# Output projection, second layer and gate with each image row as a 64-wide operand

### What does this kernel compute?

```python
x = x + _L0_conv_ref(_ln_c(x), w_qkv, pos_emb, w_out, b_out)   # roll, qkv, softmax(q k^T + pos + mask) v, w_out, roll back
t = _to_tokens(x)
t = t + _L0_ffn_ref(_ln_t(t), gate_w, gate_b, w1, b1, w2, b2)
...
scores = jnp.einsum('bsd,de->bse', x, gate_w) + gate_b
probs = jax.nn.softmax(scores, axis=-1)                         # top 2 kept and rescaled
h = jax.nn.gelu(jnp.einsum('bsd,edh->ebsh', x, w1) + b1[:, None, None, :], approximate=False)
y = jnp.einsum('ebsh,ehd->ebsd', h, w2) + b2[:, None, None, :]
out = jnp.einsum('bse,ebsd->bsd', masked, y)
```

### What was edited?

Each image row now begins a half of the partitions: row 2t at partition 0 and row 2t+1 at partition 64 of tile t, with 8 partitions unused in each half. All token-on-partition tiles grow from 112 to 128 partitions, the DMAs write the second row at partition 64, and the transposes take 128 (last tile 64) partitions instead of 112 (56). In the output projection, the gate and the second layer each tile's stationary operand is split in two slices of 64 columns, one per image row, written to output partitions 0 to 63 and 64 to 127 in turn; the last tile has one slice. The copies out of the transposes skip the unused columns.

```diff
-TP = 2 * SIDE
 TILES = 4
-TPAD = TP * TILES
+TPAD = 2 * SIDE * TILES
...
+            def halves(t):
+
+                return [(odd, (2 * t + odd) * SIDE) for odd in range(2) if 2 * t + odd < WS]
+
             def transpose_tiles(u, name, src, order):
                 ps = take(u, name)
                 for t in range(TILES):
-                    p = TP if t < TILES - 1 else SIDE
-                    ins = nc.tensor.transpose(ps[0:C, t * TP:t * TP + p], src[0:p, t, :], order[0:p, 0:p])
+                    p = 2 * SLOT if t < TILES - 1 else SLOT
+                    ins = nc.tensor.transpose(ps[0:C, t * 2 * SLOT:t * 2 * SLOT + p], src[0:p, t, :],
+                                              order[0:p, 0:p])
...
                     for c in range(CHUNKS):
-                        ins = nc.tensor.matmul(ps[0:TP, t * C:(t + 1) * C], oT[:, c, t * TP:(t + 1) * TP],
-                                               wo[:, c, :], start=(c == 0), stop=(c == CHUNKS - 1))
+                        for odd, at in halves(t):
+                            ins = nc.tensor.matmul(ps[SLOT * odd:SLOT * odd + SLOT, t * C:(t + 1) * C],
+                                                   oT[:, c, at:at + SLOT], wo[:, c, :],
+                                                   start=(c == 0), stop=(c == CHUNKS - 1))
...
                 for t in range(TILES):
-                    ins = product(ps[0:TP, t * E:(t + 1) * E], lambda n: tT[n][:, t * TP:(t + 1) * TP],
-                                  lambda n: gw_hl[n][:, :])
+                    for n, (w, x) in enumerate(((0, 0), (0, 1), (1, 0))):
+                        for odd, at in halves(t):
+                            ins = nc.tensor.matmul(ps[SLOT * odd:SLOT * odd + SLOT, t * E:(t + 1) * E],
+                                                   tT[x][:, at:at + SLOT], gw_hl[w][:, :],
+                                                   start=n == 0, stop=n == 2)
...
                     for j in range(EC):
-                        ins = nc.tensor.matmul(ps_h[0:TP, t * C:(t + 1) * C],
-                                               hT[:, e * EC + j, t * TP:(t + 1) * TP], w2s[:, e * EC + j, :],
-                                               start=(j == 0), stop=(j == EC - 1))
+                        for odd, at in halves(t):
+                            ins = nc.tensor.matmul(ps_h[SLOT * odd:SLOT * odd + SLOT, t * C:(t + 1) * C],
+                                                   hT[:, e * EC + j, at:at + SLOT], w2s[:, e * EC + j, :],
+                                                   start=(j == 0), stop=(j == EC - 1))
...
         def rolled_view(ps):
 
-            return ps[0:C, 0:T].rearrange("p (r w e) -> p w r e", w=NW, e=WS)
+            return token_rows(ps)[:, :, :].rearrange("p r (w e) -> p w r e", w=NW)
+
+        def token_rows(ps):
+
+            return ps[0:C, 0:WS * SLOT].rearrange("p (r s) -> p r s", s=SLOT)[:, :, 0:SIDE]
```

More of the change, by code:

```diff
@@ L157, in metaformer_block @@
         score_scale = sb("score_scale", [128, 1])
[L158 to L161, removed]
+        b2s = sb("b2s", [128, E, C])
+        bos = sb("bos", [128, C])
+        tris = sb("tris", [128, TILES, E, E])
+        scratch = sb("scratch", [128, 1])
         ident = sb("ident", [128, 128])
-        rolls = sb("rolls", [TP, TP])
+        rolls = sb("rolls", [128, 128])
         mirrored = sb("mirrored", [N, N])
@@ L168, in metaformer_block @@
         bias = sb("bias", [128, 4, N])
[L169 to L182, removed]
+        minus_half = sb("minus_half", [128, TILES])
+        eps = sb("eps", [128, 2, TILES])
+        waited = sb("waited", [128, 1])
+        x_in = sb("x_in", [128, TILES, C])
+        xr = sb("xr", [128, TILES, C])
+        xb = sb("xb", [128, TILES, C])
+        x1 = sb("x1", [128, TILES, C])
+        st1, st2 = sb("st1", [128, TILES, 6]), sb("st2", [128, TILES, 6])
+        mv1, mv2 = sb("mv1", [128, TILES, 2]), sb("mv2", [128, TILES, 2])
+        ve1, ve2 = sb("ve1", [128, TILES]), sb("ve2", [128, TILES])
+        rs1, rs2 = sb("rs1", [128, TILES]), sb("rs2", [128, TILES])
+        xhat = sb("xhat", [128, TILES, C])
         xT = [sb(f"xT_{n}", [C, TW], F16) for n in ("high", "low")]
@@ L191, in metaformer_block @@
         oT = sb("oT", [128, CHUNKS, TPAD])
-        that = sb("that", [TP, TILES, C])
+        that = sb("that", [128, TILES, C])
         tT = [sb(f"tT_{n}", [C + 1, TPAD], F16) for n in ("high", "low")]
         hT = sb("hT", [128, UP, TPAD])
[L195 to L204, removed]
+        gmax, gsum, ginv = sb("gmax", [128, TILES]), sb("gsum", [128, TILES]), sb("ginv", [128, TILES])
+        gex, gp = sb("gex", [128, TILES, E]), sb("gp", [128, TILES, E])
+        above, equal = sb("above", [128, TILES, E, E]), sb("equal", [128, TILES, E, E])
+        rank, kept = sb("rank", [128, TILES, E]), sb("kept", [128, TILES, E])
+        ksum, kinv = sb("ksum", [128, TILES]), sb("kinv", [128, TILES])
+        gate = sb("gate", [128, TILES, E])
+        yb = [sb(f"yb{n}", [128, TILES, C]) for n in range(2)]
+        biased = sb("biased", [128, TILES, C])
+        weighted = sb("weighted", [128, TILES, C])
+        acc = sb("acc", [128, TILES, C])
         mm = [ctx.enter_context(nc.psum_tensor(f"mm{n}", [128, 512], F32)) for n in range(6)]
@@ L297, in pieces @@
             def pieces(tile, a, b):
-                return ((tile[0:SIDE, 0:2, :], a[:, 0:4:2, :]), (tile[SIDE:TP, 0:2, :], a[:, 1:4:2, :]),
-                        (tile[0:SIDE, 2:4, :], b[:, 0:3:2, :]), (tile[SIDE:TP, 2, :], b[:, 1, :]))
+                return ((tile[0:SIDE, 0:2, :], a[:, 0:4:2, :]), (tile[SLOT:SLOT + SIDE, 0:2, :], a[:, 1:4:2, :]),
+                        (tile[0:SIDE, 2:4, :], b[:, 0:3:2, :]), (tile[SLOT:SLOT + SIDE, 2, :], b[:, 1, :]))
             def spread_keys():
@@ L589, in rolled_view, with tT_view @@
         def rolled_view(ps):
-            return ps[0:C, 0:T].rearrange("p (r w e) -> p w r e", w=NW, e=WS)
+            return token_rows(ps)[:, :, :].rearrange("p r (w e) -> p w r e", w=NW)
+        def token_rows(ps):
+            return ps[0:C, 0:WS * SLOT].rearrange("p (r s) -> p r s", s=SLOT)[:, :, 0:SIDE]
+        def tT_view(half):
+            return tT[half][0:C, 0:T].rearrange("p (r s) -> p r s", s=SIDE)
         def xT_view(half):
@@ L603, in _ @@
                              (gws[C:C + 1, :], gate_b.rearrange("(o e) -> o e", o=1)),
-                             (b2s[:], b2.rearrange("(o e) c -> o e c", o=1).broadcast_to([TP, E, C])),
-                             (bos[:], b_out.rearrange("(o c) -> o c", o=1).broadcast_to([TP, C])),
-                             (tris[:], tri.rearrange("(o t) e f -> o t e f", o=1).broadcast_to([TP, TILES, E, E]))):
+                             (b2s[:], b2.rearrange("(o e) c -> o e c", o=1).broadcast_to([128, E, C])),
+                             (bos[:], b_out.rearrange("(o c) -> o c", o=1).broadcast_to([128, C])),
+                             (tris[:], tri.rearrange("(o t) e f -> o t e f", o=1).broadcast_to([128, TILES, E, E]))):
                 act.dma_start(dst, src).then_inc(weights_in, 16)
@@ L649, in gate_exponentials @@
                 copied(act, u, "gate")
-                nc.scalar.activation(gex[:, :, :], gex[:, :, :], ACT.Exp, scale=drop[0:TP, 2:3]).then_inc(gate_exp, 1)
+                nc.scalar.activation(gex[:, :, :], gex[:, :, :], ACT.Exp, scale=drop[0:128, 2:3]).then_inc(gate_exp, 1)
             def down_copy(s, e):
@@ L659, in down_copy @@
                     act.wait_ge(biased_done, s * E)
-                copy(yb[e % 2][:, :, :], ps_h[0:TP, 0:TILES * C].rearrange(
+                copy(yb[e % 2][:, :, :], ps_h[0:128, 0:TILES * C].rearrange(
                     "p (t c) -> p t c", c=C)).then_inc(yb_done, 1)
@@ L664, in tT_copy @@
                 ps = full(u, "T2")
-                copy(tT[0][0:C, 0:T], ps[0:C, 0:T]).then_inc(tT_high, 1)
+                copy(tT_view(0), token_rows(ps)).then_inc(tT_high, 1)
             def gelus(u, ns):
@@ L807, in residual @@
                     dve.wait_ge(seeded, i)
-                nc.vector.tensor_tensor(x1[:, :, :], mm[u.bank("y")][0:TP, 0:TILES * C].rearrange(
+                nc.vector.tensor_tensor(x1[:, :, :], mm[u.bank("y")][0:128, 0:TILES * C].rearrange(
                     "p (t c) -> p t c", c=C), xb[:, :, :], ALU.add).then_inc(mm_read[u.bank("y")], 1)
@@ L813, in gate_logits @@
                 dve.wait_ge(mm_filled[u.bank("gate")], u.earlier("gate") + 1)
-                raw = mm[u.bank("gate")][0:TP, 0:TILES * E].rearrange("p (t e) -> p t e", e=E)
+                raw = mm[u.bank("gate")][0:128, 0:TILES * E].rearrange("p (t e) -> p t e", e=E)
                 nc.vector.tensor_reduce(gmax[:, :], raw, AX.X, ALU.max).then_inc(gate_step, 1)
@@ L828, in tT_low @@
             def tT_low(u, s):
-                low_halves(u, "T2", tT[1][0:C, 0:T], mm[u.bank("T2")][0:C, 0:T], tT[0][0:C, 0:T], tT_high, s)
```

(17 more changed lines are left out.)

### Where does the old version spend its time?

One profiled execution on the slowest core, in us unless ns is written; L12 is line 12 of the kernel. 1 busy time (PEld: TensorE's weight loads), 2 busy tenths in 40 slices (PEclk: granted clock), 3 DMA queues, 4 the chain that ended last, 5 costly groups with the idle time before them and its releaser, 6 DMA issues.

```text
span 4914.5 us, 143904 instructions
## 1 busy us (share of the span) xinstructions
PE 4780.7 (97%) x52484; PEld 3679.9 (75%) x52484; DVE 3711.6 (76%) x9895; ACT 3019.0 (61%) x6016; POOL 2085.3 (42%) x2444
## 2 busy tenths in 40 slices
PE   6999999999999999999999999999999999999998
PEld 4777777777777777777777777777777777777776
DVE  7777777777777777777777777777777777777775
ACT  4666666666666666666656666666666666666665
POOL 2444444444444444444444444444444444444444
PEclk9999999999999999999999999999999999999999
DMA  2111111111111111111111111111111111111110
GB/s 45 31 27 27 27 31 27 27 27 31 27 27 27 28 30 27 27 26 31 26 28 26 32 26 28 26 32 26 27 27 31 27 27 27 31 27 27 27 30 14
DMA packets 233620, 137.59 MB, mean 28 GB/s; under 512 B 183595, under 2 KB 233499, under 8 KB 233596
## 3 DMA queue, kind: packets, MB, share of 16 engines
q1 hardware_dynamic: 230744, 135.68, 11.7%
q10 hardware_dynamic: 2852, 1.58, 0.1%
HBM read 40.80 MB, written 19.27 MB: 12 GB/s over the span
## 4 chain that ended last, share of the span: by engine, by line
PE 53%; ACT 22%; DVE 19%; issue 4%; ACTq 1%; DMA 0%; DVEq 0%; SPq 0%; POOL 0%; POOLq 0%
PE mm L378 16%; PE mm L477 13%; PE ps_s L415 9%; ACT vd L614 9%; DVE that L750 7%; ACT hT L670 7%; PE mm L442 6%; DVE rowsum L783 4%; PE mm L426 3%; ACT prob L639 3%; DVE prob L787 3%; PE mm L385 3%; ACT L639 3%; DVE st L741 2%; PE mm L400 2%
## 5 line engine op out<-in xcount | busy, mean ns | idle before, releaser
L477 PE MATMUL mm<-w2s,hT 128*112 128x96 f32 x12288 | 1298.2, 262 | 2.8 <-ACT yb L614 2.7
L477 PEld LDWEIGHTS mm<-w2s,hT 128*112 128x112 f32 x12288 | 1258.1, 178 | 48.1 <-issue 39.3
L670 ACT ACTIVATE hT<-mm,drop 128x392 f32<-128x392 f32 x1536 | 824.7, 587 | 188.6 <-PE mm L378 177.5
L980 POOL TENSOR_TENSOR ve<-mv,eps 112x4 f32<-112x4 f32 x256 | 51.6, 202 | 2011.8 <-DVE mv L745 2011.5
L991 POOL TENSOR_TENSOR biased<-yb,b2s 112x384 f32<-112x384 f32 x512 | 546.9, 1068 | 696.7 <-ACT yb L614 696.7
L766 DVE SCALAR_TENSOR_TENSOR prob<-ps_s,score_scale,bias 128x392 f32<-128x392 f32 (+1 forms) x1024 | 488.2, 518 | 376.7 <-PE ps_s L415 369.8
L614 ACT ACTIVATE probT<-mm 128x392 f32<-128x392 f32 (+1 forms) x1024 | 369.4, 413 | 595.9 <-PE mm L426 595.9
L614 ACT ACTIVATE yb<-mm 112x384 f32<-112x384 f32 x512 | 251.0, 490 | 771.0 <-PE mm L477 771.0
L415 PE MATMUL ps_s<-kd,q 128*64 128x196 f32 x6144 | 623.7, 336 | 12.7 <-DVE prob L766 2.6
L378 PE MATMUL mm<-tT_high,w_high 97*128 97x392 f16 x1536 | 516.2, 336 | 43.6 <-ACT vd L614 41.9
L1001 POOL TENSOR_TENSOR acc<-acc,weighted 112x384 f32<-112x384 f32 x512 | 511.6, 999 | 40.2
(11 more groups left out here) (124 smaller groups left out, 8402.2 us busy)
## 6 DMA issues: line engine op xcount, KB each, us to landing
kd<-k SPq DMA_DIRECT2D x512, 147.0 KB, 2.9
x_in<-in_x SPq DMA_DIRECT2D x384, 42.0 KB
xr<-in_x SPq DMA_DIRECT2D x384, 42.0 KB
out<-acc SPq DMA_DIRECT2D x384, 42.0 KB
x_in<-in_x SPq DMA_DIRECT2D x128, 21.0 KB
xr<-in_x SPq DMA_DIRECT2D x128, 21.0 KB
out<-acc SPq DMA_DIRECT2D x128, 21.0 KB
w1s<-in_w ACTq DMA_DIRECT2D x1, 576.0 KB
```

The source lines that it names most:

```text
L477: ins = nc.tensor.matmul(ps_h[0:TP, t * C:(t + 1) * C], hT[:, e * EC + j, t * TP:(t + 1) * TP], w2s[:, e * EC + j, :], start=(j == 0), sto ...
L670: done(u, f"up{n}", nc.scalar.activation(hT[:, n, 0:T], ps[:, 0:T], ACT.Gelu, scale=drop[:, 1:2]))
```

### What were the times without the change?

| | before |
|---|---|
| time, median of 3 (lowest to highest) | 4919.78 us (4918.16 to 4922.51) |
| the profiled execution: its own time, its span | 4916.26 us, 4914.5 us |
| TensorE matmul busy | 4780.7 us, 97% |
| TensorE weight load busy | 3679.9 us, 75% |
| VectorE, ScalarE, GpSimd busy | 76%, 61%, 42% |
| granted TensorE clock over the span | 0.999 |
| second layer, line 477 | 12288 instructions, busy 1298.2 us |
| output projection, line 451 | 3072 instructions, busy 321.4 us |
| chain of waits: TensorE, ScalarE, VectorE | 53%, 22%, 19% of the span |

### What happened to the run time?

The kernel now needs 0.69% more time.

| | before | after |
|---|---|---|
| time, median of 4 runs each (lowest to highest) | 4921.15 us (4918.16 to 4924.93) | 4955.17 us (4953.55 to 4957.99) |
| ratio to before, 95% interval | | 1.0069 (1.0052 to 1.0087) |
| span of the profiled execution | 4914.5 us | 4951.8 us |
| TensorE matmul busy | 4780.7 us, 97% | 4532.4 us, 92% |
| TensorE instructions (matmuls) | 52484 | 65156 |

The kernel became 0.7% slower, although TensorE is busy for 248 us less. Its idle time grew by more: by the span less the busy time from 134 to 419 us, 285 us more. The chain of waits of the kernel after shows the change of limit.

The account below looks back on a forecast made before the run. TensorE, busy 97%, was taken to bound the kernel. Groups 0.8 us and transposes 0.1 us, less the filled 0.23 us wait, gave about 0.7 us a turn, about 90 us over 128 turns: 5010 us, range 4955 to 5085 us.

Parts of the forecast that it names:

- The cost of the new matmuls: Second layer and output projection: a pair takes 218 ns against 196, a group 2.51 us, five groups 0.8 us more a turn.
- What the wide form costs: Groups before the change: 24 wide instructions last 2.35 us, 98 ns each; a lone 96-column instruction streams for 80 ns.
- TensorE is busy for 97%, so its time lands on the end: Whole kernel: TensorE takes its pieces in order, so time added to it mostly lands on the end.
- The wait, which the prediction let vanish: TensorE at the second norm: its 0.23 us wait is filled, since three of the groups stand before it.
- The gate: Gate matmuls: from 12 short instructions in 0.64 us to 21 narrower ones, about the same time.
- The wider transposes: TensorE transposes of 128 instead of 112 columns: about 0.1 us more.
- The strongest way to the other side: Split matmuls: halves hide each other's weight loads wholly; pair 160 ns, group 2.0 us, kernel near 4710 us; faster 0.08.
- the prediction had 0.7 us: Whole turn: about 0.7 us more a turn, about 90 us over 128 turns.
- The forecast of slower: Whole kernel: slower by over 0.2%, chance 0.87, predicted time 5010 us.

### Why was the prediction right in its direction and wrong in its reasons?

The main cause: the change did make TensorE faster, by 248 us of busy time, but it also moved a GpSimd addition to 0.13 us ahead of a VectorE multiplication that used to begin 0.34 us before it. The multiplication then took 1.50 us instead of 0.77 us in each turn, 91.5 us in all, on the chain that TensorE waits for. With GpSimd's addition made to wait for that multiplication, and its accumulation behind it for VectorE's next subtraction, the new form took 4863.18 us, 92 us less than as it was made and 57 us less than the old form with the same two waits (4920.15 us).

**The cost of the new matmuls: the step that failed first.** The prediction laid a line through two existing groups with 64-wide operands (24 instructions with 49 columns in 0.84 us, 12 with 196 columns in 1.15 us), read 54.5 ns an instruction at 96 columns, and concluded that two halves take 218 ns where a wide matmul took 196. Measured are 166 ns. The durations of whole groups contain a fixed part of some 0.15 us for the passage from one form to the next, and the short group carries it on 12 instructions. The starts of the single instructions of the kernel before would have shown it: with 196 columns they come in twos every 163 ns (2003.85, 2004.01, 2004.17, 2004.34 us), 82 ns each and not 96, and with 49 columns in twos every 58 ns (ten steps from 2014.84 to 2015.42 us), 29 ns each and not 35. The same line through these two gives an estimate of 46 ns at 96 columns, or 184 ns for a pair, which is below the 196 ns of the wide form. A group was forecast at 2.51 us and is 2.0 us; before it was 2.35 us. So five groups a turn gave back some 1.8 us where the prediction charged 0.8 us.

**What the wide form costs.** The prediction took the wide form's 98 ns as it stood and gave no reason why it was more than the 80 ns of streaming. With 128 stationary columns in place of 112 the same work took 113 ns an instruction, and with 64 alone 82 ns. The distance of the wide form follows the stationary operand, and two 64-wide operands in alternating halves go side by side: two instructions every 83 ns, where one alone takes 82 ns. The Trainium skill, "TensorE: Matmul & The Clock Gate", section "LDWEIGHTS (loading the stationary operand)", puts the load at the number of columns divided by 1.2 in ns, from which 93 ns for 112 and 107 ns for 128 are estimates. The distances in the traces, 98 and 113 ns, lie 5 to 6 ns above them. That it is the load that sets the wide form's distance is argued from this and was not tried by itself.

**"TensorE is busy for 97%, so its time lands on the end".** Mostly true for added time (in the new layout with wide operands TensorE was 130 us busier than before, and the kernel 85 us slower), not for time taken away. At the second norm TensorE already waited 0.23 us for VectorE before the change, so nothing taken from it between the output projection and that point could shorten the turn. The wait, which the prediction let vanish, grew to 1.13 us, because TensorE arrived earlier at a VectorE chain of unchanged length (8.3 us from the residual addition to the transposes). With both GpSimd waits added, 57 of the 248 us reached the end, and the two waits of TensorE for VectorE were still 115 and 65 us longer than before.

**The gate and the transposes.** The gate was forecast at the same length: its first to last start are 0.41 us apart (2032.61 to 2033.02 us), where they were 0.59 us apart (2015.58 to 2016.17 us). The wider transposes were put at 0.1 us a turn; their two groups take 0.66 and 0.65 us from start to start where they took 0.60 and 0.61 us, which is that.

**The strongest way to the other side.** The prediction named it rightly in its mechanism, 160 ns a pair and 2.0 us a group, against 166 ns and 2.0 us measured. Its time, 4710 us, was wrong, since it again carried TensorE's saving to the end undiminished; the kernel took 4955 us as it was made, and 4863 us with the two GpSimd waits.

**What was in no step.** GpSimd was not looked at, as an engine that is busy for 42% and waited for by nobody. In a turn, the groups gave back 1.8 us and the gate 0.2 us, the transposes cost 0.1 us, the wait for the second norm 0.9 us and the wait for the third multiplication 1.2 us (0.7 us by the collision, 0.5 us because TensorE came earlier); with rounding and the smaller waits that is the 0.27 us by which a turn grew, where the prediction had 0.7 us. The forecast of slower came out by luck, 4955 us at the edge of the range, through a cost that the prediction did not contain and with the sign of TensorE's term reversed. The Trainium skill, "SBUF — State Buffer", section "Who interferes with whom", says that a VectorE instruction with two inputs in SBUF and a GpSimd instruction that reads SBUF exclude each other for a whole instruction, and the one that issues second waits. The traces agree: the multiplication behind the addition was 0.73 us longer (0.77 to 1.50 us), the subtraction behind the accumulation 0.43 us (0.77 to 1.20 us), and in the old order GpSimd's addition was 0.29 us longer (1.00 to 1.29 us). A further sign that the cause is order: in the new kernel with the third expert's second layer alone put back to wide matmuls TensorE was busy 107 us more, and the kernel took 4899.19 us, 56 us less.

### What carries over to other kernels?

Read the distance of matmuls from the starts of single instructions, not from a group's length divided by its count; and before time is taken from the engine that seems to bound a kernel, look where it already waits for another chain, however shortly. Here that was 0.23 us a turn at the second norm, and what was taken from TensorE between the start of that chain and its end only made the wait longer, 1.13 us. When a change moves the moment at which a GpSimd instruction is released, look for a VectorE instruction on the critical chain within its length: here 0.34 us of lead turned into 0.13 us of lag cost 92 us. Two semaphore waits won it back, one for this pair and one for the pair behind it. A wait of this kind has to be followed through the instructions behind it: the first one alone won 39 us in the new kernel and lost 19 us in the old one.

### What did the runs show of the hardware that was not expected?

- Float32 matmuls with 128 contraction rows and 96 streamed columns: 113 ns an instruction with 128 stationary columns, 98 ns with 112, 82 ns with 64, and 41.5 ns with 64 in alternating halves of the output partitions.
- Slowing TensorE down by 107 us of busy time, by widening one group in five, made the kernel 56 us faster.
- In three pairs of a VectorE and a GpSimd instruction, the one that began second was delayed by what was left of the other, less 0.14 us. The multiplication met 0.87 us of GpSimd's addition and took 0.73 us longer, the subtraction met 0.57 us of the accumulation and took 0.43 us longer, and GpSimd's addition in the old order met 0.43 us of the multiplication and took 0.29 us longer.
- The four instructions that normalise ahead of the second norm's transposes (`that`) have a mean of 797 ns in the kernel after, those of the first norm (`xhat`, same operation and size) 325 ns. The mean hides two lengths: in the turn shown the four take 1.02, 1.03, 0.32 and 0.83 us, and the long ones are those that begin 0.30, 0.02 and 0.10 us after a GpSimd instruction on 384 columns. In the first strip (79.16 us) GpSimd has only one such instruction beside them, and they take 1.00, 0.32, 0.32 and 0.32 us. So the trace shows the same exclusion here, 1.9 us a turn on the chain that now sets the end; what the kernel would gain by moving GpSimd's work away from it was not tried.
